# Expert stage of an AdaLN block: when hidden units are weighed, and how the two top shares are computed

## The diff under test

In half 0 the weighing goes on with one unit per step and so stays one unit behind the products (before, it could take two and caught up). In half 1 it starts one step earlier. The two shares come from tanh(d/2) on ScalarE for both halves, in place of exp(d) (ScalarE for half 0, a power on GpSimd for half 1), a sum, a reciprocal and a product. In half 1 the steps from `h2_rows` to `combine` are each one unit step later; `combine_rows`, which sends the weights off, stays at step 19.

```diff
-    FIRST_WEIGHED = (4, 7)
+    FIRST_WEIGHED = (4, 6)
+    WEIGHED_A_UNIT = (1, 2)
...
-                ("rms_root", 7, 5), ("rms_scale", 9, 6), ("h2_rows", 13, 9), ("h2_rest", 14, 10),
-                ("logits", 15, 11), ("best_logit", 15, 11), ("logits_exp", 15, 11), ("find_first", 17, 11),
-                ("find_second", 20, 12), ("difference", 22, 13), ("difference_exp", 23, 13),
-                ("block_residual", 24, 24), ("shares", 24, 14), ("combine", 25, 14),
+                ("rms_root", 7, 5), ("rms_scale", 9, 6), ("h2_rows", 13, 10), ("h2_rest", 14, 11),
+                ("logits", 15, 12), ("best_logit", 15, 12), ("logits_exp", 15, 12), ("find_first", 17, 12),
+                ("find_second", 20, 13), ("difference", 22, 14), ("difference_tanh", 23, 14),
+                ("block_residual", 24, 24), ("shares", 24, 15), ("combine", 25, 15),
...
                     late = u - h * NM - FIRST_WEIGHED[h] + 1
-                    limit = min(h * NM + NF + max(2 * late, 0), (h + 1) * NM, u)
+                    limit = min(h * NM + NF + max(WEIGHED_A_UNIT[h] * late, 0), (h + 1) * NM, u)
...
-                elif kind == "difference_exp" and a == 1:
-                    pool.wait_ge(s_dd, 2)
-                    pool.tensor_tensor(r1[:, 5, :], e_base[:, 0:TPH], r1[:, 4, :], ALU.pow).then_inc(s_de, 1)
...
-                elif kind == "difference_exp" and a == 0:
-                    act.wait_ge(s_dd, 1)
-                    act.activation(r1[:, 5, :], r1[:, 4, :], ACT.Exp).then_inc(s_de, 1)
+                elif kind == "difference_tanh":
+                    act.wait_ge(s_dd, a + 1)
+                    act.activation(r1[:, 5, :], r1[:, 4, :], ACT.Tanh, scale=0.5).then_inc(s_de, 1)
...
             def shares(h):
                 dve.wait_ge(s_de, h + 1)
-                link(dve.tensor_scalar(r1[:, 6, :], r1[:, 5, :], 1.0, None, ALU.add))
-                link(dve.reciprocal(r1[:, 6, :], r1[:, 6, :]))
-                link(dve.tensor_tensor(r1[:, 7, :], r1[:, 5, :], r1[:, 6, :], ALU.mult))
+                link(dve.tensor_scalar(r1[:, 6, :], r1[:, 5, :], -0.5, 0.5, ALU.mult, ALU.add))
+                link(dve.tensor_scalar(r1[:, 7, :], r1[:, 5, :], 0.5, 0.5, ALU.mult, ALU.add))
```

More of the change, by code:

```diff
@@ L367, in adaln_block @@
         s_dd = sem("top_two_difference")
-        s_de = sem("top_two_exp")
+        s_de = sem("top_two_tanh")
         s_cm = sem("combine_weights")
```

## The computation

```python
h2 = rmsnorm(X, norm2_w).reshape(B * S, d)
logits = h2 @ router_w                        # 8 experts
probs = softmax(logits)
topw, topi = top_k(probs, 2)
topw = softmax(topw)                          # the two shares of a token
combine = sum(one_hot(topi, 8) * topw[..., None], axis=1)
shared = swiglu(h2, sh_gate, sh_up, sh_down)
gate, up = h2 @ e_gate[e], h2 @ e_up[e]       # each of 8 experts, 128 -> 256
eout = (silu(gate) * up) @ e_down[e]          # 256 -> 128
return X + shared + sum(eout[e] * combine[:, e])
```

## Where the time went without the edit

| what | before |
|---|---|
| median of 3 runs | 218.73 us (216.72 to 218.87) |
| the profiled execution, its time | 217.91 us |
| its span on the slowest core (core 5) | 216.1 us (cores: 211.7 to 216.1) |
| busy over the span: TensorE, VectorE, ScalarE, GpSimd | 84%, 75%, 53%, 64% |
| chain that ended last: PE, DVE, POOL, ACT, issue | 42%, 29%, 16%, 5%, 6% |
| L1319 product, x36 | 15.0 us busy, mean 418 ns |
| L728 low part on GpSimd, x36 | 29.5 us busy, mean 848 ns |
| granted TensorE clock, 176 to 182, 182 to 188, 188 to 194, 194 to 200 us | 1.00, 0.74, 0.69, 1.00 |
| TensorE busy in the same stretches of 6 us | 5.25, 3.73, 6.00, 6.00 us |

### Its profile

One profiled execution on the slowest core, in us unless ns is written; L12 is line 12 of the kernel. 1 busy time (PEld: TensorE's weight loads), 2 busy tenths in 40 slices (PEclk: granted clock), 3 DMA queues, 4 the chain that ended last, 5 costly groups with the idle time before them and its releaser, 6 DMA issues.

```text
span 216.1 us, 4700 instructions; the slowest of 8 cores (211.7 to 216.1 us)
## 1 busy us (share of the span) xinstructions
PE 182.4 (84%) x1727; PEld 121.6 (56%) x1727; DVE 163.1 (75%) x364; ACT 113.5 (53%) x230; POOL 137.6 (64%) x226
## 2 busy tenths in 40 slices
PE   6987696999999776875899998989789697799993
PEld 6855441445899762332234343434249696699981
DVE  7556898999958758389678888688945888937990
ACT  4575097111111433441678888788695653535760
POOL 7845979996995000031567877586782678656991
PEclk9999999999999996599589999999999999679999
DMA  3600000000000004007721122201206100015001
GB/s 81 142 3 6 6 0 2 0 0 3 0 0 3 0 0 146 3 2 140 148 76 23 53 76 73 74 12 64 76 5 159 35 3 0 0 49 151 0 3 49
DMA packets 9862, 8.99 MB, mean 42 GB/s; under 512 B 1360, under 2 KB 8432, under 8 KB 9840
## 3 DMA queue, kind: packets, MB, share of 16 engines
q1 hardware_dynamic: 9552, 8.56, 16.0%
q10 hardware_dynamic: 288, 0.13, 0.4%
HBM read 6.84 MB, written 0.28 MB: 33 GB/s over the span
## 4 chain that ended last, share of the span: by engine, by line
PE 42%; DVE 29%; POOL 16%; issue 6%; ACT 5%; POOLq 0%; DVEq 0%; ACTq 0%
DVE negm L1217 10%; POOL act_lo L728 7%; PE psum L1502 6%; PE psum L1606 4%; POOL rojections_then_products L668 4%; PE psum L1647 4%; PE psum L1375 3%; PE psum L1396 3%; PE psum L1475 2%; PE psum L1676 2%; POOL tb L648 2%; PE psum L1678 2%; PE psum L1677 2%; PE psum L1575 2%; DVE psum L1080 2%
## 5 line engine op out<-in xcount | busy, mean ns | idle before, releaser
L1217 DVE TENSOR_REDUCE negm<-psum 128x1 f32<-128x512 f32 x64 | 40.8, 685 | 10.3 <-PE psum L1606 9.6
L728 POOL TENSOR_TENSOR act_lo<-parts,act_hi 128x256 fp32r<-128x256 f32 x36 | 29.5, 848 | 12.6 <-ACT act_hi L960 12.6
L911 ACT ACTIVATE ex<-psum 128x1024 f32<-128x1024 f32 x32 | 31.9, 1020 | 4.9 <-PE psum L1632 4.8
L1676 PE MATMUL psum<-h_hi,w_hi 128*128 128x256 f32 x72 | 22.2, 308 | 3.0 <-DVE parts L1319 3.0
L1606 PE MATMUL psum<-ks,qs 64*128 64x512 bf16 x64 | 22.8, 408 | 1.5 <-DVE negm L1217 0.8
L960 ACT ACTIVATE act_hi<-parts 128x256 fp32r<-128x256 f32 x36 | 15.0, 416 | 16.2 <-DVE parts L1326 15.9
L1319 DVE TENSOR_TENSOR parts<-psum,ex 128x256 f32<-128x256 f32 x36 | 15.0, 418 | 10.4 <-ACT ex L949 10.2
L1647 PE MATMUL psum<-ex,v_ext 128*32 128x256 f32 x256 | 21.2, 404 | 1.8 <-ACT ex L911 1.7
L1678 PE MATMUL psum<-h_lo,w_hi 128*128 128x256 f32 x72 | 21.0, 292 | 0.0
L1677 PE MATMUL psum<-h_hi,w_lo 128*128 128x256 f32 x72 | 21.0, 292 | 0.0
L723 POOL TENSOR_TENSOR w_lo<-w_raw,w_hi 128x384 fp32r<-128x384 f32 x18 | 17.9, 997 | 0.5 <-ACT w_hi L926 0.5
(11 more groups left out here) (284 smaller groups left out, 452.4 us busy)
## 6 DMA issues: line engine op xcount, KB each, us to landing
w_raw<-w_experts SPq DMA_DIRECT2D x9, 384.0 KB, 3.1
cb_first<-combine_rows SPq DMA_DIRECT2D x8, 128.0 KB, 3.4
ex<-combine_rows SPq DMA_DIRECT2D x8, 128.0 KB, 3.5
qs<-parts SPq DMA_DIRECT2D x6, 128.0 KB, 3.4
ks<-parts SPq DMA_DIRECT2D x6, 128.0 KB, 3.8
x_tok<-x SPq DMA_DIRECT2D x1, 256.0 KB, 3.1
wmod_sb<-wmod SPq DMA_DIRECT2D x1, 256.0 KB, 3.1
w_attn_sb<-w_attn SPq DMA_DIRECT2D x1, 256.0 KB, 3.5
```

Source lines behind the costliest of these rows:

```text
L728: pool.tensor_tensor(act_lo[:, u % NA, :], hid[:, u % NH, :], act_hi[:, u % NA, :], ALU.subtract).then_inc(s_alo, 1)
L911: act.activation(ex[:, n % NX], psum[:, 3 + 2 * (n % 2):5 + 2 * (n % 2), :], ACT.Exp, scale=SCALE).then_inc(s_ex, 1)
L1217: dve.tensor_reduce(negm[:, w % 2, i // 2, i % 2:i % 2 + 1], ring_bank(u), AX, ALU.max, negate=True).then_inc(s_rel_dve, 1)
L1676: pe.matmul(dst, w_hi[:, e, columns], rhs_hi, start=start, stop=False, skip_group_check=True)
```

## On the chip

Faster: a run takes 0.73% less time than it did.

The changed kernel takes 216.33 us (median; 215.51 to 219.59) against 218.23 us before (216.38 to 218.87), 21 executions each: ratio 0.9927, 95% interval 0.9908 to 0.9946, so 1.6 us faster. Executions in which one die was disturbed are left out of the ratios.

A forecast was written before the change was run, and what follows sets the result against it. VectorE was taken as the limit up to the store of half 1's combine weights, GpSimd's low parts at the end. Terms of -0.8, -0.45 and -0.2 summed to -1.45 us: 217.3 us, between 215.2 and 219.2.

The forecast's parts named there:

- The largest term: Half 1's weighing on VectorE starts one step sooner: 1.1 us, less 0.3 us for the weights' landing, leaving -0.8 us.
- Half 0's weighing only moves: Half 0's weighing at one unit a step: counted as no gain, with ten steps of lag said to cover it.
- 0.45 us for the shorter shares: VectorE before the store: reciprocal gone (0.2 us with its link), product of 0.45 us becomes about 0.2 us: -0.45 us.
- 0.2 us for the later router steps: TensorE gets one more unit before waiting for the scaled rows; VectorE is full behind that point, so -0.2 us.
- The way to a slower kernel: Tanh in ScalarE's queue delays a silu, VectorE waits up to 0.9 us, low clock lasts longer: about 220.5 us.

## Looking back

### Why the sum was right and its terms were not

The kernel ends with GpSimd's row of low parts (13.9 to 15.0 us without a gap), so what counts is when that row starts. Two things can hold it: the unit step at which half 1's weighing begins, which TensorE's pace sets, and the landing of half 1's combine weights, which VectorE's top-two chain, a store of 2.3 us and loads of 3.9 us set. In the kernel before the step held it on the cores that ended last: with the wait for the weights taken away altogether the kernel took 1.0005 of its time. Five of its eight cores had TensorE at 1.2 GHz for 5.5 to 6.0 us, and of these four waited for no weights and one 0.5 us; the other three waited 0.7 to 1.9 us. In the changed kernel the landing holds it: with the same wait taken away it takes 0.9864 instead of 0.9927 of the time before, and as it stands VectorE waits 1.5 to 3.0 us for the weights on its eight cores.

The main cause of the gain is that no core has the long stretch at 1.2 GHz any more. What that stretch costs shows between the cores of one execution of the kernel before with the wait for the weights taken away: the row of low parts ended 50.3 to 51.1 us from the load of the silu table on the five cores with the stretch, and 48.3 to 48.4 us on the three without it, at about the same waits of TensorE ahead of it. In all seven kernels that took less time than the one before, the changed one among them, no core had the long stretch; in the two edited kernels that didn't, four and five cores had it. With the stretch gone the landing takes over as the limit, and the changed kernel sends the weights 1.0 us sooner (27.71 against 28.71 us from the table load, median of eight cores).

The edit that does most of this alone is half 0 weighed one unit a step: in the kernel before it gives 0.9946, 1.2 of the 1.6 us. It puts one weighing behind the sending of the weights (15 instead of 16 of half 0 come before it) and lets the squares of half 1's norm go ahead of a high part that had waited 1.53 us, so the weights are sent 0.89 us sooner (27.82 us). TensorE waits less, and its slow stretch is at most 3.4 us on all cores, so that unit 25's product, which opens the weighing, ends at 33.43 instead of 35.35 us (medians). But it isn't needed: the changed kernel with half 0 at two units a step again keeps 0.9938, 1.4 us. It has no long stretch either, and the later router steps or the shorter shares, each alone, remove it too.

Point by point:

- Forecast 217.3 us, a gain of 1.45 us; measured 1.6 us by the ratio, and 216.33 us. The time before was 218.23 us as median of 21 executions and not the 218.73 us of three from which the sum started; that is 0.5 us of the difference. The gain came out by luck: one term was worth nothing, and terms that were sized too low or at nothing made up for it.
- The largest term, 0.8 us for starting half 1's weighing one step sooner, failed. Alone in the kernel before it gave 0.9988 (interval 0.9966 to 1.0009), and the changed kernel without it took 0.9913. The landing was reckoned at 195.1 to 195.9 us from the slowest core's loads and charged with 0.3 us. The runs showed that there is no earlier start to be had: the wait for the weights took its place, 2.27 us on the slowest core of the run with this edit alone. Looking at one core hid that: it waited for no weights, while four other cores already waited 0.5 to 1.9 us with the old start.
- "Half 0's weighing only moves", counted as nothing, was the step that missed most: alone it gives 1.2 us, the largest gain of any one edit. The count of operations was right, and wrong was to look at totals where order decides: the weighing that moves leaves VectorE's queue ahead of the send, and the high part that waits for it leaves ScalarE's queue ahead of the squares.
- 0.45 us for the shorter shares: the operations themselves did shrink by 0.5 us (from 1.4 to 0.9 us on the slowest core of each), but the weights' send got 0.13 us of it, as VectorE then waited 0.33 us for the silu behind the tanh. The edit alone gave 0.9968, 0.7 us (interval 0.1 to 1.3 us), more than forecast and by another way: no core had the long slow stretch.
- 0.2 us for the later router steps: alone 0.9972, 0.6 us (0.1 to 1.1). TensorE's wait for the scaled rows fell from 1.7 to 0.5 us; the size was put too low because the clock was left out.
- The way to a slower kernel (220.5 us, the tanh holding up ScalarE's queue so that VectorE waits 0.9 us) was real as a mechanism, at 0.33 us, and did not lengthen the slow clock. The 220.5 us were not worked out from any row.

The parts don't add: singly they give 0.54, 0.28, 0.32 and 0.12%, together 0.73%. That fits a kernel in which several edits each remove the same stretch, and the landing takes over once the unit step no longer holds.

What stays open: how the gain splits between the clock and the sooner send. The kernel with everything but half 0's new order took 0.9938 while its weights were sent no sooner (28.68), and the later router steps or the shorter shares alone, also without the long stretch and sent no more than 0.13 us sooner, took 0.9972 and 0.9968; the intervals overlap. No run held the clock up with nothing else changed: its cost is read between cores of one run, and why one core keeps its clock through the same waits is not known. And the landing itself varies: from the send to the first weighing, with a wait for the weights on all eight cores, the medians of the eight cores in single executions lay between 6.1 and 7.0 us, more than some of the differences that are to be explained.

### What to carry to other kernels

Before counting on an earlier start, look on every core, not on the slowest alone, at how long before its use the data has landed; a start moved past the landing buys a wait. In a kernel of several in-order queues, an operation that is moved and not removed can still be worth the most, if it stood ahead of a chain that others wait for. Where TensorE waits in a row of short gaps, price what the clock costs after them as well as the gaps, and compare the cores of one execution: here some had the slow stretch and some not, which prices it without a further run.

### What the runs showed of the hardware

- The slow stretch comes in few lengths: per core the 0.41 us matmuls added up to either 0.2, or 2.6 to 3.6, or 5.3 to 6.0 us in most of the ten profiled kernels, and three edits, each alone, brought the stretch from the long to the short kind or to none on every core. They also took 0.8 to 1.0 us off TensorE's waits (all its waits from the silu table load to the send, medians of eight cores: 5.03 us before; 4.27, 4.22 and 4.00 us with one edit each). The total of the waits doesn't decide alone: of the eight cores of the kernel before, three with 5.0 us of waits had 0.2 us of slow matmuls, and two with 4.2 and 4.3 us had the long stretch.
- The store of 8 KB of weights took 1.8 to 3.0 us from issue until the loads behind it could be issued, on cores of the ten profiled kernels, and 2.0 to 3.0 us between cores of one program. The Trainium skill, "DMA: Bandwidth & Descriptors", in its anatomy of one DMA (of the GpSimd path), gives a fixed cost of about 2.0 us, most of it the receipt of the write at the target memory; the 2.29 us of the slowest core here, for a store issued by SyncE, agrees in size, and no run here splits it.
- A load that spreads 128 KB over the partitions took 2.8 to 6.0 us to land in the kernel before and 2.8 to 6.8 us in the changed one, over all eight cores; the median of one core's eight loads lay between 3.2 and 5.4 us. What makes cores differ was not tried.
- The tanh between two silus took 0.20 us on ScalarE, with no table load around it.
